# Packed start loads and a new order of steps in a cross-attention and mixture-of-experts kernel

### What is the reference?

```python
def xattn(x, cond, q_w, q_b, kv_w, kv_b, proj_w, proj_b):      # x is layernormed by the caller
    q = (x @ q_w + q_b).reshape(B, N, H, hd).transpose(0, 2, 1, 3)
    kv = (cond @ kv_w + kv_b).reshape(B, condN, 2, H, hd)
    k = kv[:, :, 0].transpose(0, 2, 1, 3)
    v = kv[:, :, 1].transpose(0, 2, 1, 3)
    attn = softmax(einsum('bhnd,bhmd->bhnm', q * scale, k))
    out = einsum('bhnm,bhmd->bhnd', attn, v).transpose(0, 2, 1, 3).reshape(B, N, C)
    return out @ proj_w + proj_b

def ffn(x, gamma, beta, router_w, W1, W2):
    xn = layernorm(x) * gamma + beta
    probs = softmax(einsum('btd,ed->bte', xn, router_w) / TEMP)
    w, idx = top_k(probs, 2)
    wdense = sum(one_hot(idx, E) * w[..., None], axis=-2)
    h = silu(einsum('btd,edf->betf', xn, W1))
    y = einsum('betf,efd->betd', h, W2)
    return einsum('bte,betd->btd', wdense, y) + x

x = x + xattn(layernorm(x), ctx, ...)
x = x + ffn(x, ...)
```

### Which lines change?

Eighteen small loads become four packed ones, `wa` (identity, q weights, router weights, five columns), `kvw`, `wb` (projection weights and the two bias rows) and `consts`, and tok and the two rows of `pair` are loaded at LX(2); the spare rows go with XS(0). All four quarters of the selectors are loaded at once, into xr and two buffers of x1, and ScalarE copies them ahead of all its other steps. VectorE's first use of the constants moves from the start to LT(0), and both clears of kd by GpSimd come first. All times in `PAIR` and `CHUNK` are other ones, even and odd pairs have tables of their own, and `SCATTER` goes from 66.0 to 114.0, where the step that makes the row numbers (TP16) goes from 66.552 to 110.975 and the last of a pair (PR) from 26.246 to 59.021 and 53.819. PR additionally waits for zz and c_sel, whose tiles it would overwrite.

```diff
@@ -27,19 +27,23 @@
 TEMP = 1.5
-N_LDW, N_LDV, N_CV = 6 * 16, 13 * 16, 21
+N_LDV, N_CV = 16, 21
 ONE_EPS, EPS_EPS = 1.0 + EPS, EPS * EPS
...
 PERIOD = 10.0
-PAIR = dict(KD=-6.694, SC00=-1.342, SC01=0.953, SC10=2.794, SC11=4.894, MT=6.843, ND=7.500, ST00=10.494, EX00=10.544, ST01=12.046,
-            EX01=12.714, ST10=13.726, EX10=13.776, ST11=15.168, EX11=15.954, PV=18.892, OE=19.384, OT=21.259, ON=24.460, PR=26.246)
-CHUNK = dict(LX=-71.094, A0=-37.125, CT=-36.320, A1=-32.605, A2=-32.555, XH=-32.008, XP=-30.446, XT=-28.842, QP=-22.040, KP=-21.275,
-             QL=-20.108, KL=-18.952, KG0=-14.102, QG0=-12.582, QG1=-12.010, KG1=-11.559, KG2=-11.147, KG3=-10.803, QG2=-7.132,
-             QG3=-4.471, VP=3.685, B0=36.892, B1=37.204, B2=40.072, B3=40.122, XR=45.536, XS=47.646, ZT=48.719, RT=50.779,
-             LT=50.829, LS=50.879, LE=50.929, TP0=51.516, TP1=54.578, TP2=54.628, TP3=54.678, TP4=54.728, TP5=54.778, TP6=54.828,
-             TP7=56.287, TP8=58.612, TP9=59.378, TP10=60.094, TP11=61.382, TP12=61.726, RK=64.779, TP13=64.943, TP14=65.280,
-             TP15=66.502, TP16=66.552)
-SCATTER, SCATTER_GAP, LAYER = 66.0, 2.0, 0.8
+PAIR = (dict(KD=0.363, SC00=8.744, SC01=9.954, SC10=11.196, SC11=14.515, MT=18.658, ND=19.186, ST00=25.441, EX00=25.623,
+             ST01=27.423, EX01=27.641, ST10=28.185, EX10=28.235, ST11=29.238, EX11=29.694, PV=36.312, OE=37.271, OT=45.195,
+             ON=48.772, PR=59.021),
+        dict(KD=1.902, SC00=7.287, SC01=12.609, SC10=14.895, SC11=17.269, MT=18.129, ND=18.179, ST00=20.797, EX00=20.980,
+             ST01=26.238, EX01=26.595, ST10=27.958, EX10=28.749, ST11=31.736, EX11=33.971, PV=37.798, OE=37.928, OT=39.140,
+             ON=42.332, PR=53.819))
+CHUNK = dict(LX=-55.292, A0=-29.785, A1=-23.724, A2=-17.894, XH=-13.375, CT=-11.659, XT=-9.507, QP=-6.963, KP=-5.423, QL=-5.140,
+             KL=-3.012, KG0=0.335, KG1=2.999, XP=3.101, KG2=3.395, KG3=3.554, QG0=4.242, QG1=6.244, QG2=6.631, QG3=7.661, VP=19.957,
+             B0=66.516, B1=73.075, B2=74.318, B3=89.346, ZT=90.171, XR=90.911, RT=93.798, LT=94.813, LS=94.863, LE=98.668,
+             TP0=98.718, TP1=101.269, TP2=102.113, TP3=104.148, TP4=104.198, TP5=105.374, TP6=105.424, TP7=106.271, TP8=107.281,
+             TP9=107.331, TP10=107.381, TP11=107.662, TP12=107.712, RK=110.466, TP13=110.516, TP14=110.741, TP15=110.791,
+             TP16=110.975, XS=111.046)
+SCATTER, SCATTER_GAP, LAYER = 114.025, 2.0, 0.8
 
@@ -77,9 +81,9 @@
 
-    timed = [(PERIOD * p + t, named(name, p)) for p in range(NP) for name, t in PAIR.items()]
+    timed = [(PERIOD * p + t, named(name, p)) for p in range(NP) for name, t in PAIR[p % 2].items()]
     timed += [(2 * PERIOD * c + t, named(name, c)) for c in range(NC) for name, t in CHUNK.items()]
-    end = PERIOD * (NP - 1) + PAIR["PR"]
+    end = PERIOD * (NP - 1) + PAIR[(NP - 1) % 2]["PR"]
     for c in range(NC):
...
@@ -205,20 +209,17 @@
         xn = tile(st, "xn", [128, TC], F, 2)
-        tri = tile(st, "tri", [128, 128])
         ones = tile(st, "ones", [128, 128])
-        tri24 = tile(st, "tri24", [128, 24, 24])
-        places = tile(st, "places", [128, 9])
-        p512, eoff = places[:, 0:1], places[:, 1:9]
-        eo2 = tile(st, "eo2", [128, 25])
+        consts = tile(st, "consts", [128, 770])
+        tri, tri24 = consts[:, 0:128], consts[:, 128:704].rearrange("p (a b) -> p a b", a=24)
+        p512, eoff, eo2 = consts[:, 704:705], consts[:, 705:713], consts[:, 713:738]
+        iot = consts[:, 738:770].rearrange("p (i e) -> p i e", e=8)
         tokf = tile(st, "tokf", [128, 4], F, 2)
...
         ws = tile(st, "ws", [128, 4, 512], R)
-        idf = tile(st, "idf", [128, 128])
+        wa = tile(st, "wa", [128, 272])
+        idf, qwf, rwf, cols = wa[:, 0:128], wa[:, 128:256], wa[:, 256:264], wa[:, 264:272]
         selr = tile(st, "selr", [128, 16, 128], R)
-        rwf = tile(st, "rwf", [128, 8])
-        cols = tile(st, "cols", [128, 8])
-        iot = tile(st, "iot", [128, 4, 8])
         nhalf = tile(st, "nhalf", [128, 2, 4])
@@ -265,15 +266,14 @@
         xb0 = tile(st, "xb0", [128, 4, ROW])
-        stg = xr
+
+        stg = xr[0], xr[1], x1[0], x1[1]
 
         sa = ExitStack()
-        qwf = tile(sa, "qwf", [128, 128])
-        kwf = tile(sa, "kwf", [CD, 128])
-        vwf = tile(sa, "vwf", [CD, 128])
-        pwf = tile(sa, "pwf", [128, 128])
-        vbb = tile(sa, "vbb", [CS, 128])
-        pbb = tile(sa, "pbb", [128, 128])
+        kvw = tile(sa, "kvw", [CD, 256])
+        kwf, vwf = kvw[:, 0:128], kvw[:, 128:256]
+        wb = tile(sa, "wb", [128, 384])
+        pwf, pbb, vbb = wb[:, 0:128], wb[:, 128:256], wb[0:CS, 256:384]
         xin = tile(sa, "xin", [128, 4, 128], F, NX)
@@ -369,15 +369,10 @@
                     c_load(c)
-
-            def sel_load(g):
-                w.wait_ge("c_sel", g - 1)
-                load(stg[g % 2][:, :, :], sel[:, 4 * g - 8:4 * g - 4, :], f"ld_sel{g % 2}")
-
-            def XT(c):
-                if c == 0:
-                    sel_load(2)
-                    sel_load(3)
+                if c == 2:
+                    load(tokf[0][:, :], tok, "ld_t")
+                    load(pair[0][:, 1, :], cst[:, 770:786], "ld_p")
+                    load(pair[1][:, 1, :], cst[:, 770:795], "ld_p")
 
@@ -399,6 +394,8 @@
                 load(res[4 * c:4 * c + 4].rearrange("b n d -> n b d"), xr[c % 2][:, :, :], f"sx{c % 2}")
+                if c == 0:
+                    load(xs[E * AREA:, :].rearrange("(p q) w -> p (q w)", q=4), spare[BLK:, :].rearrange("(p q) w -> p (q w)", q=4), "pads")
 
@@ -466,22 +463,14 @@
             x_load(0)
-            load(idf[:, :], ident, "ld_id")
+            load(wa[:, :], wa_in, "ld_a")
             c_load(0)
-            for dst, src in ((qwf[:, :], qw), (kwf[:, :], kw), (rwf[:, :], rwT), (cols[:, 0:1], qb),
-                             (cols[:, 1:2], kb), (cols[:, 4:5], one24)):
-                load(dst, src, "ld_w")
-            for g in range(2):
-                load(stg[g][:, :, :], sel[:, 8 + 4 * g:12 + 4 * g, :], f"ld_sel{g}")
-            for dst, src in ((vwf[:, :], vw), (pwf[:, :], pw), (vbb[:, :], vb), (pbb[:, :], pb), (cols[:, 2:3], gam),
-                             (cols[:, 3:4], bet), (iot[:, :, :], iota), (tri[:, :], cst[:, 0:128]),
-                             (flat(tri24), cst[:, 128:704]), (places[:, :], cst[:, 704:713]),
-                             (eo2[:, :], cst[:, 713:738]), (pair[0][:, 1, :], cst[:, 738:754]), (pair[1][:, 1, :], cst[:, 738:763])):
-                load(dst, src, "ld_v")
-            load(tokf[0][:, :], tok, "ld_t")
-            load(xs[E * AREA:, :].rearrange("(p q) w -> p (q w)", q=4), spare[BLK:, :].rearrange("(p q) w -> p (q w)", q=4), "pads")
-            w.wait_ge("ld_t", 16)
-            stages = {"LX": LX, "XT": XT, "KD": KD, "ND": ND, "XS": XS, "WL": WL, "WS": WS, "PD": PD, "BX": BX, "BW1": BW1, "BW2": BW2, "RL": RL, "YL": YL}
+            load(kvw[:, :], kvw_in, "ld_kv")
+            for g in range(4):
+                load(stg[g][:, :, :], sel[:, (4 * g + 8) % 16:(4 * g + 8) % 16 + 4, :], f"ld_sel{g}")
+            load(wb[:, :], wb_in, "ld_b")
+            load(consts[:, :], cst[:, 0:770], "ld_v")
+            stages = {"LX": LX, "KD": KD, "ND": ND, "XS": XS, "WL": WL, "WS": WS, "PD": PD, "BX": BX, "BW1": BW1, "BW2": BW2, "RL": RL, "YL": YL}
             for name, *at in order:
@@ -498,7 +487,7 @@
             def XT(c):
-                w.wait_ge("ld_id", 16)
+                w.wait_ge("ld_a", 16)
                 w.wait_ge("xh", 4 * c + 4)
@@ -507,14 +496,13 @@
             def QP(c):
-                w.wait_ge("ld_w", N_LDW)
                 w.wait_ge(*freed("XT", c))
...
             def CT(c):
-                w.wait_ge("ld_id", 16)
+                w.wait_ge("ld_a", 16)
                 w.wait_ge(f"lc{c % 3}", 16 * (c // 3 + 1))
...
@@ -612,6 +600,7 @@
             def PR(p):
+                w.wait_ge("ld_b", 16)
                 w.wait_ge(*freed("ON", p))
...
@@ -712,21 +700,18 @@
             def sel_copy(g):
-                w.wait_ge(f"ld_sel{g % 2}", 16 * (g // 2 + 1))
-                eng.copy(selr[:, (4 * g + 8) % 16:(4 * g + 8) % 16 + 4, :], stg[g % 2][:, :, :]).then_inc(sems["c_sel"], 1)
+                w.wait_ge(f"ld_sel{g}", 16)
+                eng.copy(selr[:, (4 * g + 8) % 16:(4 * g + 8) % 16 + 4, :], stg[g][:, :, :]).then_inc(sems["c_sel"], 1)
 
...
                 eng.copy(xTf[:, :], t[:, :]).then_inc(sems[s], 1)
-                if c == 0:
-                    sel_copy(0)
-                    sel_copy(1)
 
...
                 t, _, _ = bank("QP", c)
-                w.wait_ge("ld_w", N_LDW)
+                w.wait_ge("ld_a", 16)
                 w.wait_ge("q", c + 1)
@@ -740,13 +725,10 @@
                 t, _, _ = bank("KP", c)
-                w.wait_ge("ld_w", N_LDW)
+                w.wait_ge("ld_a", 16)
                 w.wait_ge("k", c + 1)
...
```

(40 more changed lines are left out.)

### What did one profiled run look like?

How to read it: one execution, slowest core, us unless ns; L and a number is a source line. 1 busy time by engine, 2 the same in 40 slices (tenths; PEclk the granted TensorE clock), 3 DMA queues, 4 the chain that set the end, 5 groups by cost and what they waited for, 6 DMA issues and landing times.

```text
span 728.5 us, 16854 instructions
## 1 busy us (share of the span) xinstructions
PE 638.9 (88%) x5772; PEld 506.3 (70%) x5772; DVE 501.2 (69%) x1591; ACT 487.0 (67%) x843; POOL 452.3 (62%) x626
## 2 busy tenths in 40 slices
PE   0689999999999999899999889899999999999920
PEld 0467677777777777677777668778888888888720
DVE  2255676666767766667687637787888888899933
ACT  0547777757777777577775648778777777788710
POOL 3211437757777877577776756466777766667670
PEclk9979999979999999799999959999999999999975
DMA  7421425333524352333122167789988887899826
GB/s 208 107 76 41 123 54 171 80 119 96 163 75 144 86 174 73 122 91 114 47 58 77 51 209 234 248 311 329 312 298 287 271 269 231 280 341 367 333 95 220
DMA packets 107868, 127.20 MB, mean 175 GB/s; under 512 B 41755, under 2 KB 64168, under 8 KB 107624
## 3 DMA queue, kind: packets, MB, share of 16 engines
q1 hardware_dynamic: 96392, 102.26, 45.0%
q0 software_dynamic: 9088, 19.68, 7.7%
q10 hardware_dynamic: 2304, 4.20, 1.5%
HBM read 81.56 MB, written 40.86 MB: 168 GB/s over the span
## 4 chain that ended last, share of the span: by engine, by line
PE 66%; ACT 11%; POOL 7%; DMA 6%; issue 5%; DVE 3%; SPq 2%; POOLq 0%; ACTq 0%
ACT P L777 7%; PE po L594 6%; PE pt L581 6%; PE ps L565 4%; DMA qc<-nm 3%; PE pt L496 3%; PE pt L498 2%; PE pt L497 2%; PE ps L496 2%; PE pm L687 2%; PE ps L497 2%; PE pm L665 2%; PE ps L498 2%; PE pm L688 2%; PE pm L689 2%
## 5 line engine op out<-in xcount | busy, mean ns | idle before, releaser
L1279 POOL DMA_INDIRECT ys<-yo,to x156 | 162.5, 1041 | 67.5 <-issue 33.4
L1272 POOL DMA_INDIRECT xs<-zz,idx x128 | 132.4, 1034 | 93.2 <-issue 70.8
L777 ACT ACTIVATE P<-pt 77x1024 f32<-77x1024 f32 x128 | 130.6, 1020 | 22.1 <-PE pt L581 21.1
L899 DVE TENSOR_REDUCE mx<-ps 128x8 f32<-128x616 f32 x128 | 101.9, 796 | 56.5 <-PE ps L565 54.9
L1146 DVE TENSOR_TENSOR sl<-sf,sh 128x512 fp32r<-128x512 f32 x156 | 107.3, 692 | 44.5 <-ACT sh L823 33.1
L581 PE MATMUL pt<-qc,kc 32*77 32x128 f32 x1024 | 65.0, 247 | 20.4 <-ACT P L777 15.1
L581 PEld LDWEIGHTS pt<-qc,kc 32*77 32x77 f32 x1024 | 46.6, 148 | 50.7 <-ACT P L777 32.8
L565 PE MATMUL ps<-kd,qc 128*128 128x308 f32 x256 | 74.8, 375 | 5.3 <-DMA kd<-kc 2.9
L821 ACT ACTIVATE sf<-pt 128x512 f32<-128x512 f32 x78 | 46.7, 599 | 41.0 <-PE pt L498 41.0
L594 PE MATMUL po<-P,v 77*18 77x128 f32 x2048 | 62.9, 275 | 0.7 <-ACT P L777 0.7
L594 PEld LDWEIGHTS po<-P,v 77*18 77x18 f32 x2048 | 53.7, 99 | 10.4 <-issue 8.9
(11 more groups left out here) (209 smaller groups left out, 1678.5 us busy)
## 6 DMA issues: line engine op xcount, KB each, us to landing
ws<-wsd SPq DMA_DIRECT2D x26, 512.0 KB
w1o<-wsd SPq DMA_DIRECT2D x26, 512.0 KB, 5.4
w2o<-wsd SPq DMA_DIRECT2D x26, 512.0 KB, 4.8
xb<-xs SPq DMA_DIRECT2D x39, 288.0 KB, 4.4
wsd<-ws SPq DMA_DIRECT2D x8, 1024.0 KB, 4.4
y<-ys SPq DMA_DIRECT2D x32, 256.0 KB, 5.1
kd<-kc SPq DMA_DIRECT2D x128, 57.8 KB
xin<-in_x SPq DMA_DIRECT2D x16, 256.0 KB, 3.8
```

Of the source, the lines that this page charges most:

```text
L777: eng.activation(P[(2 * p + i) % 4][:, two, :, :], pT[0:CS, :, :].rearrange("m j (g n) -> m j g n", g=4), ACT.Exp, scale=SCALE).then_inc(s ...
L899: eng.tensor_reduce(mx[p % 2][:, :].rearrange("n (j i g) -> n g i j", j=4, i=2)[:, 2 * h:2 * h + 2, i, :], ps[:, :, 0:KC].rearrange("n g ( ...
L1272: eng.indirect_dma_start(out=xs, out_offset=at, in_=zz[b][:, j % 4, :], in_offset=None).then_inc(sems[f"sw{b}"], 16)
L1279: eng.indirect_dma_start(out=ys, out_offset=at, in_=yo[u % NYO][:, q, :], in_offset=None).then_inc(sems[f"ys{u % NYO}"], 16)
```

### How fast was the old version?

| what | value |
|---|---|
| median of 3 runs | 737.62 us (730.59 to 741.69) |
| the profiled execution, own time | 730.33 us |
| its span in the profile | 728.5 us |
| its mean granted TensorE clock | 0.944 |
| PE busy | 638.9 us (88%), 5772 matmuls |
| PE weight loads busy | 506.3 us (70%) |
| DVE busy | 501.2 us (69%) |
| ACT busy | 487.0 us (67%) |
| POOL busy | 452.3 us (62%) |
| chain that ended last | PE 66%, ACT 11%, POOL 7%, DMA 6%, issue 5% |

### Did it help?

Slower: a run takes 2.6% more time than it did.

The changed kernel takes 763.5 us in the median of ten runs (751.5 to 773.7), against 738.0 us before (730.6 to 741.7). Five of the ten, those of 767.3 us and more, ran at a lower mean clock (0.872 to 0.879) than the others (0.890 to 0.906), and all ratios here leave such executions out: the ratio is 1.026 (1.019 to 1.032), so the change costs about 19 us. The profiled execution took 754.5 us, its span is 752.7 us.

What follows compares the result with a forecast made beforehand. Up to the expert phase TensorE, executing one fixed list in order, was taken to bound the kernel. 737.6 - 12 (start) - 12 (waits) + 7 (given back) = 721, with a somewhat higher clock 718 us; range 703 to 734 us.

Steps and rivals of the forecast that it cites:

- The start: Before the first scores: statistics wait for x alone, selectors staged at once; first scores near 24 us, minus 12 us.
- Its two parts: Before the first scores: transposes of xh at about 10.5 us, then 18 us to the scores shrink to some 13.
- The waits for P and nm: TensorE within 60 to 420 us: more work between two ST steps takes away 12 of 19.3 us.
- The steady part of the forecast: 60 to 420 us: new order shortens TensorE's stands for P and nm and VectorE's for xh; minus 12 us.
- its own wrong side: At the turn: VectorE and GpSimd make TensorE wait, the clock falls; 742 us, chance of slower 0.07.
- 3 us for a higher clock: TensorE's granted clock: fewer stands leave it somewhat higher than 0.89, taking 721 to 718 us.
- What was given back at the turn: Deeper pipeline drains more slowly, about 4 us more; router work and row scatters in the expert phase, 1 us.
- The forecast's own way to a slower kernel: Turn: late router steps and scatters precede what expert blocks need; 25 us against the gain, 742 us, slower 0.07.
- 7 given back: Slower pipeline fill and drain, about 4 us in 420 to 500 us and 2 at the start; expert phase 1.

### Why was the prediction wrong?

The forecast was 718 us (703 to 734), faster; measured were 763.5 us in the median against 738.0 us, and the ratio to the kernel before is 1.026 (1.019 to 1.032). The main cause: the new times put ZT, TensorE's transposes of zz, only 0.8 units behind B3, the GpSimd step that makes zz (8.6 units before), and B3 itself right behind the last row scatter out of the same buffer, whose data must have left it. TensorE stood 30.2 us for zz, and the clock fell in or behind eight of these stands. With ZT moved 4.2 units back, and the router steps RT, LT and LS behind it, the kernel takes 718.2 us, ratio 0.969 (0.965 to 0.974): this distance is worth 5.6% of the time.

**The start: right.** It was to bring the first scores from 36.3 to about 24 us and gain 12 us. They run at 24.05 us, and the new loads with the old order take 725.5 us, ratio 0.983 (0.977 to 0.988), so 13 us. Its two parts missed a little and cancelled: the transposes of xh run at 9.08 us instead of the 10.5 that were forecast, and from there to the scores it is 15 us instead of 13.

**The waits for P and nm: right, and under-sized.** Of the 19.3 us that TensorE stood for the exponentials P and the row maxima nm in 60 to 420 us, 12 were to go; 17.5 us went (14.5 + 4.8 became 1.1 + 0.7). VectorE's 41.3 us for xh went as well. The argument, that steps with enough other work lie between two ST steps, held.

**The step that failed.** The steady part of the forecast was summed from the waits that the old trace shows, and asked only of them whether the new order shortens them. A wait that the new order makes of its own was put at nothing without a reason; it measured 30.2 us, the stands of TensorE for zz. (A smaller one came with it: TensorE's waits for kd grew from 2.9 to 7.5 us.) To see it took the reading of neighbours in the new table: B3=89.346, ZT=90.171, and the last scatter of the chunk two before, 114.025 + 14 - 40 = 88.025. In the old table the last scatter (40.0) stood as close to B3 (40.122), so that neighbourhood looked harmless; but there B2's small GpSimd steps lay between them, and ZT was 8.6 units away. The timelines show it, first the kernel before, then after:

```profile
224.35 0.96 POOL L1272 DMA_INDIRECT xs<-zz,idx  x1 [0.31 <-issue]
225.69 0.28 POOL L1233 TENSOR_SCALAR ve<-mv 128x4 f32<-128x4 f32 x1 [0.38 <-DVE mv L859]
...
228.48 0.20 POOL L1240 TENSOR_TENSOR xg<-rs,ng 128x4 f32<-128x4 f32 x1
229.80 1.74 POOL L1209 TENSOR_SCALAR zz<-x,ng,rs 128x128 f32<-128x128 f32 x4 [1.12 <-issue]
```

```profile
225.73 1.03 POOL L1257 DMA_INDIRECT xs<-zz,idx  x1 [0.16 <-issue]
231.31 1.72 POOL L1196 TENSOR_SCALAR zz<-x,ng,rs 128x128 f32<-128x128 f32 x4 [4.55 <-issue]
```

From the end of the last scatter on GpSimd to the start of zz it is 4.5 us in both. In the code the start of zz waits until the scatter's data has left the buffer, and after the change the DMA packets of this scatter run from 229.3 to 230.8 us, 0.5 us ahead of zz at 231.31. Before, 3 of the 4.5 us were filled with other work and TensorE was not at ZT yet; after, TensorE stood 3.86 us for zz. With the spacing of the scatters cut from 2.0 to 1.6 units, so that the last one leaves earlier, the stands fell to 15.1 us and the kernel to 732.1 us, ratio 0.984 (0.977 to 0.991). The Trainium skill, page "DMA: Bandwidth & Descriptors", section "Anatomy of one DMA — SWDGE (gpsimd) path", gives a DMA issued by GpSimd about 2.0 us and its bytes over 436 GB/s, which makes an estimate of 2.2 us for one scatter of 128 rows of 576 bytes. In this trace it is 5.6 us from the scatter's start on GpSimd (225.73) to the start of zz (231.31), with the DMA engines 94% busy in 229 to 233 us, and the measurement counts.

**The clock: the wrong sign.** The prediction named its own wrong side, "the clock falls", but placed it at the turn only, and credited the kernel 3 us for a higher clock. The granted clock went from 0.944 to 0.901. All 12 falls ahead of the last matmul in the trace of the changed kernel begin in or within 2 us behind a stand of TensorE of 1 us or more, 8 of them at stands for zz, the others at kd and at the experts' tables. That stands bring falls was shown by giving TensorE superfluous matmuls at these places: the clock of the profiled execution went to 0.939 and the ratio from 1.026 to 1.003, 17 us back with no wait for zz taken out of the code and 31.9 us of work added. And the fault alone, ZT moved up to 1.9 units behind B3 in the old kernel, made 46.2 us of stands but a loss of 102 us (839.2 us, ratio 1.139); TensorE was busy 65.5 us longer with the same matmuls. Stands are not the only occasion, though. With ZT moved back the clock still fell to 0.51 in 113 to 123 us, and with the scatters closer together it was at 0.50 from 361 to 415 us, each time behind 18 us or more at 1.00 with TensorE busy for at least 97% of them; why is open. The 3 us credited for a higher clock are not shown either: with ZT moved back it was 0.911 to 0.938 in eight executions, beside 0.916 to 0.933 in the kernel before. The Trainium skill, page "TensorE: Matmul & The Clock Gate", section "HAM oscillation — how this bites in real kernels", describes such a chain in a kernel whose matmuls wait for DMAs: TensorE waits between bursts of matmuls, its clock is halved, and the next burst starts slow. The trace agrees for the larger stands, with 139 matmuls in the 19 us behind a stand of 3.86 us, where 260 run when the stand is partly filled.

**What was given back at the turn: the size was off.** 4 us were expected at the turn and 1 in the expert phase. From the last scores to the first transposes of the experts it is 34.0 us instead of 19.7, and the expert phase is 21 us longer, 286 against 265. Stands for zz and the clock are in both. But also with ZT moved back it is 30.7 us and 275 us, so 11 and 10 us more than before. Part of this is no loss: in the changed kernel 120 matmuls fewer than before run between the first and the last scores and 110 more between the last scores and the experts' first. The rest was not taken apart by a run. The forecast's own way to a slower kernel put 25 us here, by late router steps. The 21 us that stay with ZT moved back are near that, but that kernel gains 19 us in the scores (355 us instead of 374) and is faster than before, so this was not what made the change slower. In its expert phase TensorE waits for a block's rows (4.0 us), for VectorE's yo (3.8 us) and for the expert tables (2.1 us); of these three, the kernel before has only the wait for yo (3.4 us).

**Sum.** The start gave 13 us. The new order was put at 8 us of gain (12 for the waits, 3 for the clock, 7 given back). It cost 32 us as it stands (ratio from 0.983 to 1.026), and gains 10 us with ZT moved back (from 0.983 to 0.969). So without the fault the ratio is 0.969, and the forecast of 718 us is a ratio of 0.973. That the two agree is partly luck, since more came from the waits and more was given back at the turn than was said. The fault costs 5.6%, some 42 us. About 17 of them are clock, by the run with the added matmuls; the other 25 are near the 27 us that TensorE no longer stands for zz with ZT moved back (30.2 us against 3.4). This split is an estimate.

### What carries over to other kernels?

When a table of step times is replaced, do not only ask what becomes of the waits in the old trace; for each step of the bounding engine list what it waits for on another engine and how many units, and how much work, lie between the two in the new order, the DMA landings that the maker itself waits for included. A buffer reused by a step right behind the DMA that reads it puts the whole landing (4.5 us here) into whatever stands behind that step. And where the bounding engine is TensorE at full clock, expect that such stands can cost more than their length: 46 us of them cost 102 us here, and 30 us cost some 42, though 15 us cost only some 11 (ratio 0.984 with closer scatters, against 0.969).

### What was not expected of the hardware?

Work that nobody needs can pay. Two matmuls of 512 columns ahead of each wait for zz, 31.9 us of TensorE time in all, made the kernel 17 us faster than without them; the granted clock stayed at 1.00, for instance, in 233 to 252 us, where it had been 0.51. And the clock's answer to a stand varied: behind the stand of 3.86 us it stayed low for 20.5 us, behind one of 4.91 us for 10.2 us, and one of 2.49 us for yo had no fall behind it at all. With closer scatters it fell without a stand ahead of it, and stayed low for some 54 us.
